# A vision-transformer tower: projections over 192 rows with their last 64 rows on either half of TensorE's array

### Which function is being tuned?

```
x: (64, 3, 96, 96) -> 6 x 6 patches of 16 x 16 -> tokens (64, 37, 192)    # a class token and 36 patches
h  = patches @ W (768 x 192) + b + pos
h += attention0(layernorm(h))      # 12 heads of 64: q, k, v are 192 -> 768 each, causal softmax, 768 -> 192
h += ffn0(h)                       # rmsnorm, 8-bit rows, ternary weights: 192 -> 2 x 512 -> silu(gate) * up -> 192
h += attention1(layernorm(h))      # 12 heads of 16: q, k, v are 192 -> 192, rotary, (erf(s) + 1) under a mask
x1 = layernorm(h) * g + b ; x1 += attention2(x1)      # 12 heads of 16, softmax
h + x1 + moe(layernorm(x1) * g + b)  # 8 experts 192 -> 768 -> 192, gelu, the best 2 of 8 by a router
```

### Which lines change?

The second block of each weight is cut to its 64 rows. Two such blocks lie above each other in one tile (`w1t`, `w3t`), the one for partitions 0 to 63 and the other for 64 to 127, and their matmuls are issued one after the other, each on 64 rows of the array and into its own bank. For that, products with b = 1 take features 0 to 63 last and 64 to 191 first. In a projection all first matmuls are issued, then the pairs, and the signals to the copying engines come with the pairs. The embedding's input comes and is worked on by halves of 148 columns. No zeros are written into `w1` and `w3`. The order of steps changes on all engines, with other fillers. A second load of ScalarE's gelu table is added in the order. The diff, cut:

```diff
 ORDER = {
     "tensor": """
-        qk0.0 turn1.2 turn1.3 scores0.0 val0.0 val0.1 turn0.0 scores0.1 quant.0 qk0.1 weight0.0 val0.2 val0.3 turn0.1
-        oturn0.0 scores0.2 scores0.3 weight0.1 turn0.2 oproj0.0 oturn0.1 weight0.2 oproj0.1 oturn0.2 turn0.3 oproj0.2
-        rturn.0 rturn.1 weight0.3 up.0 up.1 keep_up_0.1 oturn0.3 oproj0.3 keep_oturn0_2.1 rturn.2 up.2 keep_up_2.1
-        keep_oturn0_3.1 keep_up_0.1 keep_up_1.2 hturn.0 hturn.1 rturn.3 down.0 down.1 up.3 keep_hturn_0.1
-        keep_down_0.1 turn3.0 keep_up_3.2 keep_hturn_1.1 turn3.1 proj1.0 hturn.2 hturn.3 down.2 down.3 scores1.0
-        scores1.1 turn3.2 turn3.3 keep_scores1_0.1 proj1.1 weight1.0 scores1.2 oturn1.0 weight1.1 oproj1.0 scores1.3
-        oturn1.1 weight1.2 oproj1.1 weight1.3 oturn1.2 turn5.0 oproj1.2 turn5.1 oturn1.3 proj2.0 oproj1.3 scores2.0
-        turn5.2 turn5.3 scores2.1 proj2.1 turn2.0 scores2.2 scores2.3 turn2.1 weight2.0 weight2.1 oturn2.0 turn2.2
-        oproj2.0 oturn2.1 turn2.3 oproj2.1 weight2.2 weight2.3 oturn2.2 keep_weight2_2.1 keep_oturn2_1.1 oturn2.3
-        oproj2.2 oproj2.3 keep_oturn2_2.1 keep_oturn2_1.1 keep_oproj2_3.2 keep_oproj2_1.1 turn6.0 turn6.1
-        keep_oproj2_2.1 turn6.2 keep_oturn2_0.1 keep_oturn2_3.1 keep_oturn2_2.1 turn6.3 logits.0 logits.1 logits.2
-        logits.3
+        qk0.0 turn1.2 turn1.3 scores0.0 scores0.1 val0.0 val0.1 turn0.0 turn0.1 quant.0 qk0.1 weight0.0 val0.2 val0.3
+        scores0.2 weight0.1 oturn0.0 scores0.3 turn0.2 oproj0.0 oturn0.1 weight0.2 oproj0.1 oturn0.2 turn0.3 oproj0.2
+        rturn.0 rturn.1 weight0.3 up.0 up.1 oturn0.3 oproj0.3 keep_oproj0_3.1 keep_up_0.1 keep_oturn0_3.1 keep_up_1.1
+        keep_oproj0_2.2 keep_oturn0_2.1 keep_oproj0_3.1 keep_oturn0_3.1 keep_up_0.1 hturn.0 rturn.2 hturn.1 rturn.3
+        down.0 keep_rturn_2.1 down.1 up.2 up.3 keep_hturn_1.1 turn3.0 turn3.1 proj1.0 keep_up_2.1 hturn.2 hturn.3
+        keep_hturn_3.1 down.2 down.3 keep_hturn_3.1 scores1.0 scores1.1 turn3.2 turn3.3 keep_down_3.1 proj1.1
+        weight1.0 weight1.1 scores1.2 scores1.3 oturn1.0 oturn1.1 oproj1.0 oproj1.1 weight1.2 weight1.3 turn5.0
+        turn5.1 keep_scores1_2.1 keep_oturn1_1.1 oturn1.2 proj2.0 oturn1.3 oproj1.2 keep_oproj1_2.1 oproj1.3 turn5.2
+        scores2.0 turn5.3 proj2.1 scores2.1 turn2.0 scores2.2 scores2.3 turn2.1 weight2.0 weight2.1 oturn2.0 turn2.2
+        oproj2.0 oturn2.1 turn2.3 oproj2.1 weight2.2 weight2.3 turn6.0 oturn2.2 keep_oturn2_0.1 turn6.1 oturn2.3
+        oproj2.2 oproj2.3 keep_oturn2_0.1 logits.0 keep_turn6_1.2 keep_turn6_0.1 keep_oturn2_3.2 keep_oproj2_2.1
+        keep_oturn2_3.1 turn6.2 logits.1 turn6.3 keep_logits_0.1 keep_turn6_1.1 logits.2 keep_turn6_2.1 logits.3
...
-        w3 = put(r, "w3", [128, 2, W3], F32)
+        w3 = put(r, "w3", [128, W3], F32)
+        w3t = put(r, "w3t", [128, W3T], F32)
...
-        w1 = put(r, "w1", [128, 2, 3 * NH * HD], F32)
+        w1 = put(r, "w1", [128, 6 * VH], F32)
+        w1t = put(r, "w1t", [128, 3 * VH], F32)
...
-        xp = put(r, "xp", [128, NK, N], F32)
+        xp = put(r, "xp", [128, 2, NK, HALF], F32)
...
             for c in range(3):
-                sp.dma_start(xp[:, 2 * c:2 * c + 2, :], t["x"][:, 2 * c:2 * c + 2, :]).then_inc(IN[f"x{c}"], 16)
+                sp.dma_start(xp[:, 0, 2 * c:2 * c + 2, :], t["x"][:, 0, 2 * c:2 * c + 2, :]).then_inc(IN[f"x{c}"], 16)
+            for c in range(3):
+                sp.dma_start(xp[:, 1, 2 * c:2 * c + 2, :], t["x"][:, 1, 2 * c:2 * c + 2, :]).then_inc(IN[("y0", "y1", "y1")[c]], 16)
             sp.dma_start(ident[:, :], t["ident"]).then_inc(IN["ident"], 16)
             for c in range(5):
                 part = slice(c * VH, (c + 1) * VH) if c < 4 else slice(4 * VH, 6 * VH)
-                sp.dma_start(w1[:, 0, part], t["w1"][:, 0, part]).then_inc(w1_in[c], 16)
-                sp.dma_start(w1[K1:128, 1, part], t["w1"][K1:128, 1, part]).then_inc(w1_in[c], 16)
+                sp.dma_start(w1[:, part], t["w1"][:, part]).then_inc(w1_in[c], 16)
+                if c in (1, 3, 4):
+                    part = slice(c // 2 * VH, (c // 2 + 1) * VH)
+                    sp.dma_start(w1t[:, part], t["w1t"][:, part]).then_inc(w1_in[c], 16)
...
-            sp.wait_ge(C["zeros"], 3)
+            sp.wait_ge(C["zeros"], 1)
...
-            sp.dma_start(w3[:, 0, :], t["w3"][:, 0, :]).then_inc(IN["w3"], 16)
-            sp.dma_start(w3[K1:128, 1, :], t["w3"][K1:128, 1, :]).then_inc(IN["w3"], 16)
+            sp.dma_start(w3[:, :], t["w3"]).then_inc(IN["w3"], 16)
+            sp.dma_start(w3t[:, :], t["w3t"]).then_inc(IN["w3"], 16)
...
-            nc.gpsimd.memset(w1[0:K1, 1, :], 0.0).then_inc(C["zeros"], 1)
-            nc.gpsimd.memset(w3[0:K1, 1, :], 0.0).then_inc(C["zeros"], 1)
...
-            for c in range(NK // 2):
-                pe.wait_ge(IN[f"x{c}"], 32)
-                for i in range(T):
-                    for k in (2 * c, 2 * c + 1):
-                        mm = nc.tensor.matmul(ps[0:R, 2 * i, 0:D], xp[:, k, cols(i)], wtok[:, k, :],
-                                              start=(k == 0), stop=(k == NK - 1))
-                    if k == NK - 1:
-                        mm.then_inc(TK["done"], 1)
-            for _ in range(2):
-                nc.tensor.matmul(ps[:, 7, 0:128], ones[:, :], ones[:, :], start=True, stop=True)
             def turn_rows(L, i):
                 pe.wait_ge(*after(L, "y", i))
@@ -515,34 +510,63 @@
                     tr = nc.tensor.transpose(ps[:, 2 * i, c * R:(c + 1) * R], y[:, i, K1 * c:K1 * c + 128], ident[0:R, 0:R])
                 tr.then_inc(COLS[i // 2]["tr"], 1)
-            pe.wait_ge(IN["ident"], 16)
-            for i in range(2):
-                turn_rows(L1, i)
-            def by_columns(bank, a, w, c, at):
-                nc.tensor.matmul(ps[:, bank, a:a + HALF], w[:, 0, c:c + 128], xf[:, 0, at], start=True, stop=False)
-                return nc.tensor.matmul(ps[:, bank, a:a + HALF], w[:, 1, c:c + 128], xf[:, 1, at], start=False, stop=True)
-            def by_rows(bank, a, w, c, width, i):
-                nc.tensor.matmul(ps[0:R, bank, a:a + width], xf[:, 0, cols(i)], w[:, 0, c:c + width], start=True, stop=False)
-                return nc.tensor.matmul(ps[0:R, bank, a:a + width], xf[:, 1, cols(i)], w[:, 1, c:c + width],
-                                        start=False, stop=True)
+            def embed(i, c):
+                for k in (2 * c, 2 * c + 1):
+                    mm = nc.tensor.matmul(ps[0:R, 2 * i, 0:D], xp[:, i // 2, k, cols(i % 2)], wtok[:, k, :],
+                                          start=(k == 0), stop=(k == NK - 1))
+                if k == NK - 1:
+                    mm.then_inc(TK["done"], 1)
+            for half in range(2):
+                for c in range(NK // 2):
+                    pe.wait_ge(*((IN[f"x{c}"], 32), (IN["y0"], 16) if c == 0 else (IN["y1"], 32))[half])
+                    embed(2 * half, c)
+                    if half == 1 and c == NK // 2 - 1:
+                        pe.wait_ge(IN["ident"], 16)
+                        for i in range(2):
+                            turn_rows(L1, i)
+                    embed(2 * half + 1, c)
+            def upper_lower(b):
+                return slice(K1 * b, K1 * b + K1)
+            def by_columns(b, bank, m, w, c, at):
+                return nc.tensor.matmul(ps[:, bank, m * HALF:(m + 1) * HALF], w[:, c:c + 128], xf[:, 1 - b, at],
+                                        start=(m == 0), stop=False)
+            def last_columns(b, bank, m, w, c, at):
+                rows = upper_lower(b)
+                return nc.tensor.matmul(ps[:, bank, m * HALF:(m + 1) * HALF], w[rows, c:c + 128], xf[rows, b, at],
+                                        start=False, stop=(m == 2))
+            def by_rows(b, bank, a, w, c, width, i):
+                return nc.tensor.matmul(ps[0:R, bank, a:a + width], xf[:, 1 - b, cols(i)], w[:, c:c + width],
+                                        start=(a == 0), stop=False)
+            def last_rows(b, bank, a, w, c, width, i, stop=True):
+                rows = upper_lower(b)
+                return nc.tensor.matmul(ps[0:R, bank, a:a + width], xf[rows, b, cols(i)], w[rows, c:c + width],
+                                        start=False, stop=stop)
             def queries_keys0(half):
                 pe.wait_ge(*after(L1, "xt", 2 * half + 1))
-                if half == 0:
-                    pe.wait_ge(C["zeros"], 2)
-                else:
+                if half == 1:
                     pe.wait_ge(A0["vo"], 2)
                 for n in range(4):
-                    pe.wait_ge(w1_in[n], 32)
+                    pe.wait_ge(w1_in[n], (16, 32, 16, 32)[n])
                     for m in range(3):
-                        mm = by_columns(4 * half + n, m * HALF, w1, n * VH + m * 128, half_cols(half))
-                    mm.then_inc(A0["qk"], 1)
+                        by_columns(n % 2, 4 * half + n, m, w1, n * VH + m * 128, half_cols(half))
```

(137 more changed lines are left out.)

2 lines of the change are left out of this document (removed).

### What does the profiler show before the change?

How to read it: one execution, slowest core, us unless ns; L and a number is a source line. 1 busy time by engine, 2 the same in 40 slices (tenths; PEclk the granted TensorE clock), 3 DMA queues, 4 the chain that set the end, 5 groups by cost and what they waited for, 6 DMA issues and landing times.

```text
span 224.9 us, 4666 instructions; the slowest of 8 cores (221.2 to 224.9 us)
## 1 busy us (share of the span) xinstructions
PE 208.6 (93%) x1766; PEld 188.8 (84%) x1766; DVE 154.2 (69%) x367; ACT 125.4 (56%) x269; POOL 98.6 (44%) x131
## 2 busy tenths in 40 slices
PE   8778899999997778999999999999999999999992
PEld 7667759868975478798888999889999999999992
DVE  0036265839889899575848675875478998995682
ACT  2001377315666645616394958157689779876660
POOL 8527110002525252220326838563299799990000
PEclk9999999999999999999999999997999999999998
DMA  6999999930000000000000624006006246000001
GB/s 134 189 269 256 243 232 265 347 124 1 3 1 1 0 3 0 1 3 0 3 0 0 242 66 188 0 8 243 0 3 242 56 194 241 6 3 1 0 3 40
DMA packets 6718, 20.30 MB, mean 90 GB/s; under 512 B 1343, under 2 KB 3151, under 8 KB 6376
## 3 DMA queue, kind: packets, MB, share of 16 engines
q1 hardware_dynamic: 5880, 18.58, 26.4%
q0 software_dynamic: 384, 0.84, 2.4%
q10 hardware_dynamic: 432, 0.59, 1.0%
HBM read 19.78 MB, written 0.23 MB: 89 GB/s over the span
## 4 chain that ended last, share of the span: by engine, by line
PE 71%; DVE 11%; DMA 5%; ACT 4%; issue 4%; POOL 2%; ACTq 0%; DVEq 0%; POOLq 0%
PE ps L803 15%; PE ps L671 6%; DMA wtok<-in_wtok_dram 5%; PE ps L525 5%; PE ps L526 4%; PE ps L814 3%; PE ps L529 3%; PE ps L815 3%; PE ps L530 3%; PE ps L820 3%; PE ps L732 3%; PE ps L821 3%; PE ps L819 3%; PE ps L588 2%; PE ps L600 2%
## 5 line engine op out<-in xcount | busy, mean ns | idle before, releaser
L460 POOL TENSOR_TENSOR e1l<-est,e1h 128x768 fp32r<-128x768 f32 x16 | 30.1, 1895 | 37.8 <-ACT e1h L983 37.6
L1444 DVE TENSOR_TENSOR gl<-graw,gh 128x296 fp32r<-128x296 f32 x48 | 35.6, 743 | 8.3 <-ACT gh L1071 7.9
L803 PE MATMUL ps<-xT,e1h 128*128 128x296 f32 x144 | 35.2, 308 | 0.0
L803 PE MATMUL ps<-xT,e1l 128*128 128x296 f32 x96 | 28.3, 307 | 0.0
L1071 ACT CAST gh<-graw 128x296 fp32r<-128x296 f32 x48 | 21.1, 440 | 10.6 <-PE ps L821 6.0
L803 PEld LDWEIGHTS ps<-xT,e1h 128*128 128x128 f32 x144 | 25.6, 196 | 0.0
L525 PE MATMUL ps<-xf,w 128*128 128x148 f32 x108 | 22.9, 294 | 0.8 <-ACT xf L868 0.7
L1062 ACT ACTIVATE graw<-ps 128x296 f32<-128x296 f32 x48 | 20.1, 418 | 5.5 <-PE ps L803 5.4
L526 PE MATMUL ps<-xf,w 128*128 128x148 f32 x108 | 22.4, 289 | 0.0
L1437 DVE TENSOR_TENSOR graw<-graw,ps 128x296 f32<-128x296 f32 x42 | 18.9, 452 | 1.9 <-PE ps L833 1.8
L803 PEld LDWEIGHTS ps<-xT,e1l 128*128 128x128 f32 x96 | 18.9, 197 | 0.0
(11 more groups left out here) (210 smaller groups left out, 514.0 us busy)
## 6 DMA issues: line engine op xcount, KB each, us to landing
est<-in_moe_dram SPq DMA_DIRECT2D x8, 768.0 KB, 5.0
est<-in_moe_dram SPq DMA_DIRECT2D x8, 576.0 KB, 6.2
w<-in_w_dram SPq DMA_DIRECT2D x1, 1152.0 KB, 10.9
win_in<-in_win_dram SPq DMA_DIRECT2D x1, 1024.0 KB, 10.6
w<-in_w_dram SPq DMA_DIRECT2D x5, 192.0 KB, 8.0
xp<-in_x_dram SPq DMA_DIRECT2D x3, 296.0 KB, 5.8
wtok<-in_wtok_dram ACTq DMA_DIRECT2D x3, 192.0 KB, 7.0
wo<-in_wo_dram SPq DMA_DIRECT2D x1, 576.0 KB, 17.2
```

The lines of the kernel that those rows point to most:

```text
L460: nc.gpsimd.tensor_tensor(e1l[:, c, :], raw, e1h[:, c, :].bitcast(F32), ALU.subtract).then_inc(W["el"], 1)
L803: mm = nc.tensor.matmul(ps[:, 2 + j % 4, 0:N], wt, xT[:, k, :], start=(n == 0), stop=(n == 4))
L1444: nc.vector.tensor_tensor(gl[:, j % 3, :], graw[:, j % RING, :], gh[:, j % 3, :].bitcast(F32), ALU.subtract).then_inc(X["gl"], 1)
```

### What were the times without the change?

| what | value |
|---|---|
| time, median of 3 runs | 231.03 us (224.9 to 247.84) |
| time of the profiled execution | 226.7 us |
| its span on the slowest core | 224.9 us (cores: 221.2 to 224.9) |
| TensorE busy | 208.6 us (93%) |
| VectorE, ScalarE, GpSimd busy | 154.2, 125.4, 98.6 us |
| granted clock of TensorE by core | 0.981 to 1.000 |
| chain that ended last | TensorE 71%, VectorE 11%, DMA 5%, ScalarE 4%, issue 4%, GpSimd 2% |

### Faster or slower?

The edit cost 3.6% of the run time.

The kernel became slower: 234.7 us in the median against 226 to 227 us before, a ratio of 1.036 with a 95% interval of 1.033 to 1.040. The profiled execution took 234.67 us, with a span of 232.9 us on its slowest core (core 2). Some executions of either kernel take longer (up to 247.8 us before and 256.2 us after, there with a granted clock of 0.83 on two cores), and times and ratios here leave them out unless all are listed.

A forecast was written before the change was run, and what follows sets the result against it. Ahead of the untouched 74.5 us of experts, projections were taken to run at TensorE's pace. Pairs -9.5, late copies +3.5 and earlier start -1 gave -7 us: from 226.7 to 219 us, range 212.5 to 225.5.

The forecast's parts named there:

- Fillers and order count as zero: Across the kernel, the new order of steps and the other filler matmuls were given no effect on the time: 0 us.
- TensorE's work in pairs: In the projections ahead of the experts, pairing 64-row matmuls takes 8.7 to 10.6 us of work off TensorE; 9.5 taken.
- The fear that 64-row matmuls with 128-wide weights would not overlap at all: In the projections, weight loads take turns and evictions wait for pairs: about 230 us; slower was given 0.06.
- The start: At the embedding, moving the second 0.44 MB behind brings the first half about 1.7 us sooner, of which about 1 is kept.
- The give-back: Ahead of the experts, late paired results delay ScalarE's and VectorE's copies, and busy VectorE only shifts: 3.5 us of saving lost.
- the stretch that VectorE fills: In the feed-forward, VectorE is busy 9.12 of 10 us, so an earlier start only shifts it; part of the 3.5 us.

### Why was the prediction wrong?

**What was forecast and what came.** The forecast was 219 us, in a range of 212.5 to 225.5, from 226.7 us; the time is 234.7 us, 3.6% more than before. The main cause is one step that the new order of ScalarE puts too early: the sums over the feed-forward weights stand ahead of the copies of the turned rows, and wait for a load that lands between 24.6 and 31.4 us on the eight cores. TensorE is idle for 6.9 us on the slowest core, and at half clock for the next 5 us of its work. With this step alone moved back, the kernel took 1.013 of the time before instead of 1.036; with this step alone moved in the kernel before, 1.034. Most of the rest is the clock: with the step moved back, 19 more filler matmuls in the idle places of the feed-forward brought 1.013 to 1.001. That is the time of before, not the 3% below it that was forecast.

**The step that failed** is "Fillers and order count as zero": the sum put nothing, and gave no reason, for the new order of steps, which is the largest part of the diff. The order of before had a merit that the trace showed: ScalarE began those sums at 30.4 us on the slowest core, behind the copies and the first exponential, when their load had long landed (25.7 us). A step that waits for a transfer holds up everything behind it in its list, however short that is; here it was two copies of 0.2 us.

**TensorE's work in pairs**, forecast to shrink by 9.5 us: the mechanism held, the size was too large. A projection of the first attention's queries and keys went from 6.1 to 4.8 us (twice), a tile of its values from 2.60 to 2.24 us (three of four; 2.10 us the other), the projections of the second attention from 6.1 to 4.9 us (twice), and of the third from 4.4 to 3.5 us (twice), about 8 us in all. The values gave least, mostly 0.36 us of the 0.65 us that full overlap would give: a pair takes 0.80 us and not 0.65, and two full 384-wide matmuls behind 64-row ones take 1.44 instead of 1.30 us. The forecast also counted 27 pairs of 148 columns and 4 of 192; the diff makes 24 and 2, four pairs of one of each, and leaves two alone, so that full overlap would be worth 10.2 and not 10.6 us. The fear that 64-row matmuls with 128-wide weights would not overlap at all, the one way to a slower kernel in the forecast, did not come true: a pair takes 0.29 us, two in a row took 0.50. Slower came by another way.

**The start**, forecast 1 us earlier: the first projection starts 1.6 us earlier in the median of the cores (15.1 against 16.7 us). The reason given holds in part. What landed last before, at 13.7 us, were the embedding's weights. Not all inputs of the start go through one queue: these are issued by ScalarE, the images by SyncE, and the change does not touch the load of the weights. The slowest of its three parts took 8.2 to 12.1 us from issue to landing on the eight cores before, and 6.5 to 7.6 us after. That fits the images' second half no longer being loaded beside them, but no run took this apart.

**The give-back**, forecast 3.5 us for late copies and the stretch that VectorE fills, was too small. With the step moved back and more fillers, the core with the shortest span, which kept its clock, began its first projection 2.3 us ahead of the one with the shortest span before, which kept it too (14.1 against 16.4 us). It was 5.4 us ahead at the first output projection of attention 0 (47.0 against 52.4 us), 3.7 us at the first scores of the second attention (83.9 against 87.6), and 3.5 us at the end (217.7 against 221.2). So a core on its own does gain 3.5 us or 1.6%, half of the 7 us forecast, but 2.3 us of that came with the start: of some 8 us of work saved on TensorE about 1.2 us was left. What takes the rest, between 47 and 84 us and again where the last projections are, was not isolated. One piece can be seen: the new order has nine table loads on ScalarE instead of seven, 1.28 us each, and one of them lies in the chain, ahead of the queries of the third attention. The Trainium skill, "ScalarE: Activation LUTs", What ACT_TABLE_LOAD costs, has about 1283 ns for the load itself, and this trace agrees with 1.28 us. No run here took the load out.

**What the sum left out** is the clock. It took the work saved on TensorE, less the give-back, for saved time. But the faster TensorE waits more, for loads at 25 to 35 us and for VectorE and ScalarE at 65 to 95 us, and behind such idle time the granted clock fell to 0.50 on most cores; in the worst place 3.1 us of work then took 6.0 us. The profile of before has 1.00 on every core up to 140 us, with pairs absent. It loses the clock later, on six of eight cores between 145 and 160 us, and there the new order does better: no core falls there in any profile that has it, while with the old orders put back on the pairs all eight did. So the order and fillers counted at zero worked in both directions, for the worse on balance. With the pairs and all orders of before put back the kernel still took 232.8 us in the median, with TensorE idle for 4.9 us on the slowest core and 6.0 us for 3.1 us of work behind it. The Trainium skill, "TensorE: Matmul & The Clock Gate", Part 1, puts the two rates down to how busy TensorE has been; the runs agree, in that fillers in the idle places took away all dips between 50 and 140 us. That pairing itself brings the clock down is seen with the fillers in place: 30 of 64 cores kept a clock of 0.995 or more with pairs, and 30 of 32 where the halves were issued one after the other and the values took 3.18 us a tile instead of 2.24. At full clock the pairs are 4.6 us of span ahead of that order (218.9 against 223.5), in the kernel's time only about 1 us (227.0 against 228.0), for the metric is the slowest of eight cores: which core loses its clock differs from run to run, but one did in each of the eight runs with pairs and fillers. That order is slower on the values than the full matmuls of before (2.60 us), so 4.6 us is not the gain over them; the pairs undone entirely, with all else as changed, were not run.

**Open**: why the load of the feed-forward weights lands 12.8 to 17.5 us behind its issue, where it took 10.8 to 12.9 us before. Its own bytes are the same; its queue carries 0.19 MB and 528 packets more in the whole kernel. In the kernel before with the one step moved, whose loads were not touched, it took 12.0 to 16.2 us, so that spread from run to run can be a large part of it. A load ordered otherwise was not tried, nor were the sums put behind the second exponential, for which TensorE still waited 2.0 us on the slowest core with the step moved back and more fillers.

### What carries over to other kernels?

When a diff reorders the steps of an engine, look for each step that waits for a transfer, write beside it when that transfer landed in the trace, on the slowest core and on the others, and see what now stands behind it: that wait is paid in full by all of it. Count work taken from TensorE as time only where nothing else makes it wait; where something does, the idle time grows, and the clock that falls behind it can cost more than was saved, unless filler matmuls take the place. On eight cores read the spans of all of them: the slowest decides, and a gain of 1.6% on a core that kept its clock vanished in it.

### What did the runs show of the hardware?

- The same idle time has two outcomes. Behind 1.73 us without work one core kept its clock and behind 1.72 us another lost it, in the same execution of the changed kernel with its step moved back; eight records then took 1.89 and 2.75 us. A trace of one core does not tell whether a place is safe.
- A full matmul and a 64-row one of 384 columns in turns take 0.80 us each, against 0.65 us for full ones alone. The kernel before had it too: its first full one behind the 64-row score matmuls took 0.80 us, the next 0.65. So halves should be issued together, and not between full ones.
- 64-row matmuls of 148 columns issued three on one half and then three on the other still took 0.17 us each, against 0.14 in pairs and 0.25 for full ones: most of the overlap is there without strict pairs.
